# GpSimd in place of VectorE for two additions of a time-mixing attention layer

## The diff under test

The additions for v and r (16 in all) move from VectorE's list to GpSimd's; those for k stay on VectorE. In GpSimd's list the addition for v stands ahead of the step's two roots, the one for r behind them and ahead of the stores and loads. TensorE, VectorE's copy of the last column and one bias load now wait for GpSimd's semaphores.

```diff
+    def a_mix(e, gg, xm, ready, done):
+        e.wait_ge(S[ready], gg + 1)
+        xm3 = xm[:].rearrange("p (a q) -> p a q", q=256)
+        e.tensor_tensor(out=xm3, in0=xm3, in1=x3[:, :, 0:256], op=Alu.add).then_inc(S[done], 1)
...
         for gg in range(8):
+            a_mix(e, gg, g["xv"], "a_pv", "g_mv")
             if gg < 7:
                 a_root(e, 2 * gg + 2)
                 a_root(e, 2 * gg + 3)
+            a_mix(e, gg, g["xr"], "a_pr", "g_mr")
             if gg:
                 for t in (2 * gg - 2, 2 * gg - 1) if gg < 7 else ():
                     store(t)
...
-            e.wait_ge(S["v_mv"], gg + 1)
+            e.wait_ge(S["g_mv"], gg + 1)
             e.wait_ge(S["a_ek"], 4 * gg + 2)
             proj(1, g["xv"], 0, pb[1], "p_v")
...
-            e.wait_ge(S["v_mr"], gg + 1)
+            e.wait_ge(S["g_mr"], gg + 1)
             proj(2, g["xr"], 0, pb[2], "p_r")
...
-            mix(gg, g["xv"], "a_pv", "v_mv")
             if gg < 7:
                 norm(2 * gg + 2)
                 norm(2 * gg + 3)
             ternary(gg, 0)
-            mix(gg, g["xr"], "a_pr", "v_mr")
             if gg < 7:
                 norm_shift(2 * gg + 2)
                 norm_shift(2 * gg + 3)
-                e.wait_ge(S["v_mr"], gg + 1)
+                e.wait_ge(S["g_mr"], gg + 1)
                 e.tensor_copy(out=x3[:, :, 0:1], in_=x3[:, :, 256:257]).then_inc(S["v_xc"], 1)
             numerators(gg, 0)
```

More of the change, by code:

```diff
@@ L121 @@
         "v_avar", "g_astd", "v_aln", "a_aln", "p_axt", "a_axt", "v_xc", "v_dif", "a_pk", "a_pv", "a_pr",
-        "v_mk", "v_mv", "v_mr", "p_k", "p_v", "p_r", "a_ek", "a_th", "v_p", "p_z", "v_zd", "v_hl", "p_rb", "v_w",
+        "v_mk", "g_mv", "g_mr", "p_k", "p_v", "p_r", "a_ek", "a_th", "v_p", "p_z", "v_zd", "v_hl", "p_rb", "v_w",
         "v_g", "p_wo", "v_res", "v_own", "v_ready",
@@ L297, in attn_a_dma @@
             if gg == 7:
-                e.wait_ge(S["v_mr"], 8)
+                e.wait_ge(S["g_mr"], 8)
                 e.dma_start(out=b2r[:], in_=dr["b2_rep"]).then_inc(S["d_fc"], 16)
@@ L1207, in difference @@
                             in1=x3[:, :, 0:256], op=Alu.subtract).then_inc(S["v_dif"], 1)
[L1209 to L1212, removed]
         def residual(t):
@@ L1291, in attn_a_vector @@
         difference(0)
-        mix(0, g["xk"], "a_pk", "v_mk")
+        a_mix(e, 0, g["xk"], "a_pk", "v_mk")
         e.wait_ge(S["a_dec"], 1)
@@ L1337, in attn_a_vector @@
             if gg < 7:
-                mix(gg + 1, g["xk"], "a_pk", "v_mk")
+                a_mix(e, gg + 1, g["xk"], "a_pk", "v_mk")
             else:
```

## What the kernel has to compute

```python
x_prev = jnp.pad(x, ((0, 0), (1, 0), (0, 0)))[:, :-1]
k = (x * mix_k + x_prev * (1.0 - mix_k)) @ Wk.T
v = (x * mix_v + x_prev * (1.0 - mix_v)) @ Wv.T
r = jax.nn.sigmoid((x * mix_r + x_prev * (1.0 - mix_r)) @ Wr.T)
wkv = _wkv(k, v, time_decay, time_first)    # a scan over time for each head
return r * wkv @ Wo.T
...
x = x + _L0_attn_a_ref(_layernorm(x, axis=-1), ...)
x = x + _L0_ffn_ref(_layernorm(x, axis=-1), ...)
x = x + _L0_attn_b_ref(_layernorm(x, axis=-1), ...)
x = x + _L0_ffn_ref(_layernorm(x, axis=-1), ...)
```

## Baseline

| | before |
|---|---|
| time, median of 3 runs | 1719.77 us |
| lowest run | 1719.14 us |
| profiled execution: time, span of its slowest core | 1720.38 us, 1719.3 us |
| spans of the eight cores | 1713.6 to 1719.3 us |
| TensorE busy | 1510.5 us (88%) |
| VectorE busy | 1189.3 us (69%) |
| ScalarE busy | 952.0 us (55%) |
| GpSimd busy | 244.5 us (14%) |
| first three additions of xk, xv, xr | 30.9, 34.9, 41.4 us |
| last three additions of xk, xv, xr | 385.3, 394.9, 398.6 us |

### Profiler output for the unedited kernel

One profiled execution on the slowest core, in us unless ns is written; L12 is line 12 of the kernel. 1 busy time (PEld: TensorE's weight loads), 2 busy tenths in 40 slices (PEclk: granted clock), 3 DMA queues, 4 the chain that ended last, 5 costly groups with the idle time before them and its releaser, 6 DMA issues.

```text
span 1719.3 us, 27904 instructions; the slowest of 8 cores (1713.6 to 1719.3 us)
## 1 busy us (share of the span) xinstructions
PE 1510.5 (88%) x9268; PEld 823.3 (48%) x9268; DVE 1189.3 (69%) x2119; ACT 952.0 (55%) x1298; POOL 244.5 (14%) x272
## 2 busy tenths in 40 slices
PE   2477887767799999999997999999879999999998
PEld 2255555545334444444444666666534444444443
DVE  3266778778777778777753666565767777777773
ACT  4287777767456465555545444445445555556453
POOL 1000000000121212121200111111112121121210
PEclk9688998789899999999998999999889999999999
DMA  9997666546235555545144456554532424243323
GB/s 173 249 312 226 207 193 210 184 135 233 62 81 108 125 105 122 116 105 118 40 103 135 97 129 132 137 126 110 171 89 65 111 58 108 62 105 70 96 48 88
DMA packets 292574, 221.28 MB, mean 129 GB/s; under 512 B 240448, under 2 KB 240704, under 8 KB 292432
## 3 DMA queue, kind: packets, MB, share of 16 engines
q1 hardware_dynamic: 280208, 190.65, 42.3%
q0 software_dynamic: 12224, 28.84, 8.2%
HBM read 147.09 MB, written 31.46 MB: 104 GB/s over the span
## 4 chain that ended last, share of the span: by engine, by line
PE 63%; DVE 13%; DMA 10%; issue 6%; ACT 5%; SPq 2%; POOL 1%; DVEq 0%; ACTq 0%; POOLq 0%
PE pb L685 22%; PE pb L698 22%; PE pb L739 6%; DMA xt<-x 2%; DMA warena<-wr_t 2%; PE pbf L779 2%; DMA w<-w_t 2%; PE pb L779 2%; PE pb L616 2%; PE pb L763 1%; PE pbf L795 1%; DMA r_hbm<-xt 1%; DVE sa L1254 1%; PE pb L795 1%; ACT kfT L1095 1%
## 5 line engine op out<-in xcount | busy, mean ns | idle before, releaser
L685 PE MATMUL pb<-w,xqT 128*128 128x512 fp8e4 x2048 | 452.9, 382 | 14.4 <-DVE hbuf L1414 12.3
L698 PE MATMUL pb<-w,hqT 128*128 128x512 fp8e4 x2048 | 447.2, 379 | 3.7 <-DVE xt L1399 3.7
L685 PEld LDWEIGHTS pb<-w,xqT 128*128 128x128 bf16 x2048 | 199.5, 98 | 265.5 <-issue 33.9
L698 PEld LDWEIGHTS pb<-w,hqT 128*128 128x128 bf16 x2048 | 200.3, 98 | 245.8 <-issue 4.6
L1040 ACT ACTIVATE hbuf<-hbuf 128x1024 f32<-128x1024 f32 x128 | 135.1, 1055 | 292.0 <-DVE hbuf L1414 288.0
L1034 ACT ACTIVATE hq<-hq,cst 128x1024 bf16<-128x1024 f16 x128 | 136.5, 1137 | 64.5 <-DVE hq L1447 64.5
L1045 ACT ACTIVATE sqjunk<-hbuf 128x1024 fp8e4<-128x1024 f32 x128 | 135.3, 1057 | 11.7
L739 PE MATMUL pb<-xnT,warena 128*128 128x256 bf16 x1024 | 120.9, 278 | 9.2 <-DMA xnT<-xln 5.5
L1414 DVE SCALAR_TENSOR_TENSOR hbuf<-pb,warena 128x512 f32<-128x512 f32 x128 | 93.8, 747 | 50.7 <-PE pb L685 47.9
L1414 DVE SCALAR_TENSOR_TENSOR hbuf<-pb,fx,b1r 128x512 f32<-128x512 f32 x128 | 93.8, 747 | 49.1 <-PE pb L685 46.2
L739 PEld LDWEIGHTS pb<-xnT,warena 128*128 128x128 bf16 x1024 | 100.3, 100 | 25.1 <-issue 12.0
(11 more groups left out here) (223 smaller groups left out, 2155.6 us busy)
## 6 DMA issues: line engine op xcount, KB each, us to landing
w<-w_t SPq DMA_DIRECT2D x32, 1024.0 KB, 12.7
xt<-r_hbm SPq DMA_DIRECT2D x53, 512.0 KB, 4.2
w<-w_t SPq DMA_DIRECT2D x30, 512.0 KB, 9.7
stage<-w_t SPq DMA_DIRECT2D x28, 512.0 KB, 8.3
r_hbm<-xt SPq DMA_DIRECT2D x25, 512.0 KB, 3.0
y<-xt SPq DMA_DIRECT2D x16, 512.0 KB, 3.2
r_hbm<-xt POOLq DMA_DIRECT2D x8, 512.0 KB, 6.7
xt<-x POOLq DMA_DIRECT2D x8, 512.0 KB, 10.0
```

Source lines behind the costliest of these rows:

```text
L685: m = e.matmul(pb[cb % 4][:], xqT[n % 2][:, 128 * ic:128 * ic + 128], W8[:, 4096 * cb + 512 * ic:4096 * cb + 512 * ic + 512], start=(ic == ...
L698: m = e.matmul(pb[4 + oh][:], hqT[:, 128 * hc:128 * hc + 128], W8[:, o:o + 512], start=(hc == 0), stop=(hc == 31))
```

## On the chip

The edit cost 2.0% of the run time.

The changed kernel takes 1753.39 us (median of 4 runs, 1751.6 to 1770.8) where the kernel before takes 1719.77 us: a ratio of 1.0202, with a 95% interval of 1.0132 to 1.0272. The profiled execution took 1754.54 us; its cores span 1741.5 to 1753.5 us, against 1713.6 to 1719.3 us. Slower, outside the range of 1725 to 1750 us, and about twice as far from before (33.6 us) as the forecast of 1736 us. Two more runs of the kernel before took 1843.5 and 1854.9 us in a slower state of the chip, and every ratio here goes by fast runs alone, so it differs a little from the quotient of the medians.

A forecast was written before the change was run, and what follows sets the result against it. A chain through VectorE was taken to hold each step of the first attention layer; four steps 2.4 us and two 3.3 us later give 16 us, later stages unchanged: 1736 us, range 1725 to 1750 us.

The forecast's parts named there:

- What bounds the layer: a chain through VectorE: First attention layer: a chain through VectorE holds each of eight steps, so a later VectorE makes the whole step later.
- The v addition is mostly hidden: First attention layer: GpSimd's v addition, estimated at 4.3 to 4.7 us, mostly hides; its removal brings VectorE's variances 1.1 us earlier.
- The r addition is not hidden: First attention layer: r stands behind both roots and VectorE waits before copying x3's last column; numerators begin 2.4 us later.
- the gain through v: First attention layer: without the v addition in VectorE's list, the variances come 1.1 us earlier in a step.
- no cost for want of the copy: Step 7 of the first attention layer has no copy of x3's last column, so it was left out of the sum.
- Where a step waits for its x tile, in two steps, it is 3.3 us: First attention layer: in two steps that wait for an x tile, the earlier variances are lost: 3.3 us instead of 2.4.
- Six steps at 2.4 or 3.3 us make 16 us: First attention layer: four steps at 2.4 us and two at 3.3 us give 16 us; later stages are unchanged.
- GpSimd's second root, no longer beside an addition of VectorE's, is 0.9 us shorter: First attention layer: GpSimd's second root, 1.45 us beside VectorE's r addition, may become 0.9 us shorter and end near 237.4.
- The range's upper side: GpSimd's additions could stretch beside VectorE's to 6 us, giving about 1748 us; slower by over 2% had chance 0.06.
- the other side: Transfers of weights and x pace the steps, their waits swallow GpSimd's lag, VectorE keeps its 19.6 us: about 1717 us.

## Review

### Why the prediction was wrong

The main cause of the outcome is that an addition on GpSimd is not free for VectorE even where nobody waits for its result. As long as GpSimd's addition reads SBUF, for 3.73 us or more, a VectorE instruction with two inputs in SBUF that starts behind it stands still until GpSimd is through: the gate (VectorE's product of `th` and `pn`) took 3.10 us instead of 0.69 beside the v addition, and each of the 32 gates that began inside an addition, over the eight cores, ended 0.55 us behind it. VectorE carries the chain of each step, so this went into the time: of the 33 us by which the first attention layer ended later, 21.7 lie in the stretch of steps 1 to 6 (from VectorE's copy of x3's last column to its copy of the scan's last state in the next step) that the v addition falls into, and with the v addition alone on GpSimd that stretch grew by 19.2 us. An addition of GpSimd's put into the old kernel, on other data and with nothing waiting for it, lengthened it by 18.6 us and the kernel by 1.0%. A GpSimd instruction of 1.83 us that only writes left the time as it was (ratio 0.9997).

Point by point:

- *What bounds the layer: a chain through VectorE.* Right. The 33 us arose where VectorE's instructions in this layer were held or had to wait, and the rest of the kernel was unchanged, about 1268 us either way.
- *The v addition is mostly hidden, since its input is there early, GpSimd is idle and TensorE asks late.* This is the step that failed. What it says of the waits holds: no wait of TensorE's in this layer was for v on GpSimd. But the prediction asked only who waits for the result, not what else cannot run meanwhile. It priced v as a gain, 1.1 us of shorter list in four steps. With v alone moved, the shorter list and a shorter wait for an x tile gained 10.1 us over six steps, the blocking took 19.2 us in the same steps, and the layer ended 14.0 us later.
- *The r addition is not hidden, since VectorE waits for it before it copies x3's last column.* Right as a mechanism, too large in size. Without the gain through v, the prediction's terms make 3.5 us in four steps (2.4 and 1.1) and 3.3 us in two, so 20.6 us. With r alone moved the stretch around its addition grew by 13.4 us, in part because GpSimd took 3.73 us for the addition in most steps and not 4.3 to 4.7. That the layer as a whole ended 21.1 us later, close to 20.6, is luck: the other 7.7 us lie elsewhere. 2.4 of them are in step 7, where the prediction saw no cost for want of the copy, and where a scan of VectorE's beside the r addition took 3.34 us instead of 0.74. TensorE also waited for r, 6.2 us a core where it was 0.9; how much of that reached the end of the layer is not shown.
- *Where a step waits for its x tile, in two steps, it is 3.3 us.* Wrong. Only step 2 waited long in the kernel before (about 3 to 4 us), and its stretch around the r addition took 10.7 us before, 10.6 with r alone moved and 9.3 with both. That the longer steps ahead of it gave the tile more time to arrive is likely, but not shown.
- *Six steps at 2.4 or 3.3 us make 16 us, later stages unchanged.* The stretch that the 16 us were worked out for grew by just 5.2 us with both moved, 0.9 to 1.6 us in five steps. So this term was about three times too large, which hid part of what was left out for v. The moves of v and r singly make 14.0 and 21.1 us, together 35.1, close to the 33.0 of the full change. Up to about 3 us of each single one may come from the later runs and not from the move: a kernel no slower than the one before also ended the layer 3.2 us later in them.
- *GpSimd's second root, no longer beside an addition of VectorE's, is 0.9 us shorter.* Right: 0.55 us in steps 2 to 4, where it took 1.45 us before; in steps 5 and 6 it was 1.04 us either way. This held a sign of what was missed. GpSimd's root had been 0.9 us too long because VectorE's two-input addition had started ahead of it; with r back on VectorE it was 1.44 us again. Read the other way round, it suggests that a long GpSimd addition will hold VectorE's two-input instructions.
- *The range's upper side, GpSimd's additions stretching beside VectorE's.* The direction of the blocking was wrong. GpSimd's additions took 3.73 to 4.61 us; VectorE's instructions were what stretched, 47 us in all, part of which VectorE would have spent waiting for r anyway. Nor do its terms give its 1748 us: additions of 6 us instead of 4.3 to 4.7 add 1.3 to 1.7 us in six steps, which makes 1744 to 1746 us. The 1717 us for the other side stand without a sum.

The Trainium skill's "SBUF — State Buffer", section "Who interferes with whom", has this as a rule: a VectorE instruction with two SBUF inputs contends with a GpSimd instruction that reads SBUF and not with one that only writes it, because its second input comes through an interface that both share, and whichever starts first holds it for the whole instruction. These runs agree on each count: the gate's 3.10 us beside the addition, the 0.69 us of the product `pn<-pn,pb`, which has its second input in PSUM, the gate's 0.69 us beside the GpSimd instruction that only writes, and the 1.44 us of GpSimd's root behind VectorE's addition.

### What to carry to other kernels

Work moved from VectorE to GpSimd is to be priced twice: by who waits for its result, and by which VectorE instruction with two inputs in SBUF starts while it runs. The first such one then lasts until GpSimd is through, and all of VectorE's list waits behind it. The sign is already in the profile of the kernel before, where one and the same instruction has two lengths (GpSimd's root here, 0.55 and 1.45 us): look at what the other engine ran in the long cases, and turn the case round. After a change, compare the mean length of untouched instructions first, for this loss shows as busy time and not as a wait.

### What the runs showed of the hardware that was not expected

- An instruction of one element per partition with two SBUF inputs is held as long as a large one: 3.62 us instead of 0.16 behind GpSimd's r addition. The batch statistics, with one input, took their usual 0.68 to 0.69 us beside GpSimd's v addition in step 0 (33.29 to 37.02 us in the changed kernel).
- A GpSimd instruction that only writes held something else: VectorE's `TENSOR_SCALAR` from 1024 f32 to fp8 took 1.60 us instead of 0.75 where it began inside a counter of 1.83 us, and the copy `sa<-sa` up to 0.86 us instead of 0.17. The same kind of `TENSOR_SCALAR` took 4.67 us beside an added GpSimd addition of 4.07 us. The Trainium skill's "SBUF — State Buffer", section "Who interferes with whom", lists `tensor_scalar` and copies as able, under conditions on their operands, to take both of VectorE's ports and then to contend with GpSimd. These lengths agree with it.
- GpSimd adds 2048 bf16 elements per partition in 3.73 us, less than twice the 2.13 to 2.34 us that it took for 1024 f32 elements.
